# Holding back the row gathers of a local-attention layer until a later stack of the same round has landed

### What does this kernel compute?

```python
def _block_local_attn(q, k, v, window):          # window = 128
    B, H, T, D = q.shape
    ...
    k2 = jnp.concatenate([kp, kb], axis=3)        # the block before and the own block
    v2 = jnp.concatenate([vp, vb], axis=3)
    ...
    base = (j > i) & (j <= i + W)
    ...
    scores = jnp.einsum('bhnqd,bhnkd->bhnqk', qb, k2) * scale
    scores = jnp.where(mask[None, None], scores, jnp.asarray(-1e+30, scores.dtype))
    p = jax.nn.softmax(scores, axis=-1)
    out = jnp.einsum('bhnqk,bhnkd->bhnqd', p, v2)
```

### What does the change do?

One wait is added ahead of the gathers: on stack 3 of this round where the round has a back half (MAIN3), on stack 1 of this round in the first round (PRE3). The gathers of the expert layer's end (COMB) call the same function from elsewhere and are not touched.

```diff
                     pool.wait_ge(*parts_stored[i].at(l, it, 16))
                     fence(pool)
                 pool.wait_ge(*stack_ready(l, it, 2))
+                fence(pool)
+                pool.wait_ge(*stack_loaded[3 if BACK[l] else 1].at(l, it, 64))
                 fence(pool)
                 pool_gather_rows(pool, l, it)
             step.end()
```

### What did one profiled run look like?

The page is one execution under the profiler, slowest core; times in us unless marked ns, Lnnn a source line. Parts: engine busy times, 40 slices in busy tenths (PEclk is TensorE's granted clock), DMA queues, the critical chain, the costliest instruction groups (busy, mean ns, idle before and its releaser), DMA issues.

```text
span 3166.3 us, 50663 instructions
## 1 busy us (share of the span) xinstructions
PE 2889.6 (91%) x14374; PEld 1804.3 (57%) x14407; DVE 1867.4 (59%) x4502; ACT 1363.1 (43%) x1961; POOL 328.6 (10%) x353
## 2 busy tenths in 40 slices
PE   5999999999989888888879999989999599999998
PEld 2455545545544444444437777766666366666666
DVE  5656565665637777777737777762222555555552
ACT  1544453454343555555555444433233144444443
POOL 0000000000000000000021211121111311111110
PEclk7999999999996999999999999999999699999999
DMA  6423542553412212222114111132221443434440
GB/s 213 133 98 105 153 133 73 142 154 103 110 48 67 61 58 61 68 68 61 61 58 154 46 51 41 40 105 77 93 65 57 113 94 89 94 88 94 94 94 15
DMA packets 144299, 279.77 MB, mean 88 GB/s; under 512 B 22384, under 2 KB 80113, under 8 KB 134161
## 3 DMA queue, kind: packets, MB, share of 16 engines
q1 hardware_dynamic: 131760, 244.90, 26.9%
q0 software_dynamic: 10464, 28.59, 3.2%
q10 hardware_dynamic: 2016, 5.58, 0.5%
HBM read 179.31 MB, written 99.68 MB: 88 GB/s over the span
## 4 chain that ended last, share of the span: by engine, by line
PE 73%; DVE 11%; issue 5%; DMA 4%; ACT 3%; POOL 2%; SPq 1%; DVEq 0%; ACTq 0%; POOLq 0%
PE bank_u L559 7%; PE pair L599 5%; PE pair L543 5%; PE pair L700 4%; PE pair L1984 4%; PE bank L488 3%; DVE nmax L870 3%; PE pair L2900 3%; PE bank_m L2864 3%; PE bank L2425 3%; PE pair L744 3%; PE bank L2864 3%; PE bank L520 2%; PE pair L499 2%; PE pair L1406 2%
## 5 line engine op out<-in xcount | busy, mean ns | idle before, releaser
L776 ACT ACTIVATE probs<-pair 128x1024 f32<-128x1024 f32 x512 | 501.5, 1021 | 215.4 <-PE pair L543 214.2
L870 DVE TENSOR_REDUCE nmax<-bank 128x1 f32<-128x512 f32 x664 | 442.0, 685 | 214.0 <-PE bank L520 151.6
L870 DVE TENSOR_REDUCE nmax<-bank_m 128x1 f32<-128x512 f32 x360 | 246.6, 685 | 112.8 <-PE bank_m L520 66.0
L559 PE MATMUL bank_u<-probs,vext 128*32 128x512 f32 x2048 | 296.0, 652 | 0.6 <-ACT uraw L763 0.5
L520 PE MATMUL bank<-k_a,q_a 96*128 96x512 f32 x336 | 173.1, 550 | 19.7 <-DMA k_a<-parts_dram 15.9
L543 PE MATMUL pair<-q_a,k_a 98*128 98x512 f32 x512 | 172.9, 445 | 17.3 <-ACT probs L776 11.9
L2116 DVE CUSTOM_DVE_ANT_0 bank<-bank,mask_q 128x128 f32<-128x128 f32 (+1 forms) x320 | 118.5, 416 | 76.6 <-PE bank L1888 75.5
L543 PEld LDWEIGHTS pair<-q_a,k_a 98*128 98x128 f32 x512 | 90.7, 201 | 116.1 <-ACT probs L776 68.9
L2019 ACT ACTIVATE probs<-pair 128x896 f32<-128x896 f32 x128 | 115.2, 919 | 72.3 <-PE pair L1906 72.3
L1379 PE MATMUL bank<-k,q 62*128 62x512 f32 x302 | 114.8, 483 | 26.7 <-DVE nmax L870 26.7
L1984 PE MATMUL pair<-fc,hid 128*128 128x256 f32 x512 | 131.2, 382 | 6.0 <-ACT probs L2019 6.0
(11 more groups left out here) (430 smaller groups left out, 5839.1 us busy)
## 6 DMA issues: line engine op xcount, KB each, us to landing
parts_dram<-parts SPq DMA_DIRECT2D x64, 512.0 KB, 2.8
q_a<-parts_dram SPq DMA_DIRECT2D x31, 512.0 KB, 6.2
k_a<-parts_dram SPq DMA_DIRECT2D x31, 512.0 KB, 8.1
q<-parts_dram SPq DMA_DIRECT2D x97, 128.0 KB, 2.6
xs<-xres SPq DMA_DIRECT2D x24, 512.0 KB, 3.0
xl<-xs SPq DMA_DIRECT2D x24, 512.0 KB, 3.9
x_in<-xg SPq DMA_DIRECT2D x74, 128.0 KB, 2.0
yg_dram<-y_out POOLq DMA_DIRECT2D x72, 128.0 KB, 2.0
```

The lines of the kernel that those rows point to most:

```text
L559: ins = nc.tensor.matmul(bank_u[32 * h:32 * h + 32, :], vext[:, kt, kv(g, h), :], probs[:, kt % 2, h * SEQ:(h + 1) * SEQ], start=(kt == 0) ...
L776: nc.scalar.activation(probs[:, kt % 2, hp * 2 * SEQ:hp * 2 * SEQ + n], st.tile(l, name)[:, 0:n], ACT.Exp).then_inc(st.free["act"].sem, 1)
L870: nc.vector.tensor_reduce(nmax[:, g % 2, qt, h:h + 1], sc.tile(l, name)[:], AX, ALU.max, negate=True).then_inc(sc.free["dve"].sem, 1)
```

### How fast was the old version?

| | us |
|---|---|
| median of 3 runs | 3171.36 |
| lowest, highest | 3168.27, 3173.38 |
| profiled execution, its own time | 3168.03 |
| profiled execution, span in the trace | 3166.3 |
| TensorE busy (matmul) | 2889.6 (91% of the span) |
| VectorE busy | 1867.4 (59%) |
| ScalarE busy | 1363.1 (43%) |
| GpSimd busy | 328.6 (10%) |

### Did it help?

Run time went up by 0.59%.

The change made the kernel slower: 3189.22 us median (3181.05 to 3194.19, 9 runs) against 3169.40 us (3166.66 to 3173.38, 10 runs), ratio 1.0059 with a 95% interval of 1.0048 to 1.0070, which is +18.7 us (15.2 to 22.2). This ratio and those of the experiments are worked out from all the runs of both kernels and can differ a little from the quotient of the two medians. The forecast was 3178.3 us, at most 3185.5.

A forecast was written before the change was run, and what follows sets the result against it. TensorE paces the layer but hangs on data in the first round (key stack) and the MAIN3 rounds (VectorE's combine). 6 x 1.4 - 2 = +6.4 us, plus half a microsecond, gave 3178.3 us, range 3171.0 to 3185.5.

The forecast's parts named there:

- Late gathers end at the residual add and push the load of xl past the moment at which VectorE needs it, 1.4 us a round, six rounds, 8.4 us.: MAIN3 rounds: residual add queues behind late gathers, ends at 2776.8; xl lands at 2780.8, VectorE's copy starts 1.4 us later.
- VectorE has no slack there, so a round grows by about 1.4 us.: VectorE's combine in MAIN3 rounds: no slack, so each of six rounds grows by about 1.4 us (0.5 to 2.3).
- Half a microsecond for transfers that now share the DMA engines.: Transfers that now share the engines with the output store: half a microsecond added to the total.
- The first round gains 2 us, as its stack 1 lands sooner with the gathers held.: First round: TensorE's 5.40 us idle for stack 1 shrinks by 2 us, once, estimated between nothing and 5.40 us.
- Range and chances.: Whole kernel: 3171.0 to 3185.5 us; faster by over 0.2% 0.07, within 0.2% 0.38, slower by over 0.2% 0.55.

### Why the prediction had the right cause and too small a size

The main cause of the 18.7 us is GpSimd's queue. The change holds its eight gathers of expert rows back until the last of four key stacks (stack 3) has landed. Issuing them then keeps GpSimd busy for 10.9 us just where its next task, an addition into the residual (the residual add), is due. That add therefore ends late, only then may SyncE load the next base rows into the tile xl, and VectorE's combine, on which the round hangs, waits for them. Idle work of 10.8 us on GpSimd at the same place, with the gathers early, brought back 10.1 us (ratio 1.0032, 1.0021 to 1.0042) and waits for xl of 8.9 us against 9.1. Issuing two of the eight gathers early, with six still late, left no loss beyond the scatter (1.0002, 0.9991 to 1.0012), nor did holding all eight behind stack 2, the stack before (0.9992, 0.9983 to 1.0002). In both, a round took 81.1 us, as before the change.

Point by point:

- *Late gathers end at the residual add and push the load of xl past the moment at which VectorE needs it, 1.4 us a round, six rounds, 8.4 us.* Right, in mechanism and size. The trace has six waits of 1.41 to 1.62 us, 9.1 us in all. The steps came as reckoned: 10.90 us from the index copy ahead of the gathers to the add, 2.39 us for the add, 0.25 us to the issue of the load (0.3 was an estimate), 3.75 us for the load. The reckoning had GpSimd busy until 2774.4 us, where its own terms give 2763.3 + 10.9 = 2774.2; it names nothing for the 0.2 us, and the trace has 0.25 us between the landing of stack 3 and the index copy.
- *VectorE has no slack there, so a round grows by about 1.4 us.* This step failed: it took the growth of a round to be the wait alone. Rounds without a fall of the clock did grow by that, from 81.15 to 82.63 us. But the wait has a second price on TensorE, for which the sum had no term. TensorE stood idle for 1.31 to 1.68 us behind VectorE, and behind four of these six waits its granted clock fell from 2.4 to 1.2 GHz for a while, so that in one of them four matmuls took 3.61 us instead of 1.92. That cost 1.2 to 1.7 us each time, 6.2 us in the profiled execution, against none before. It does not need the late gathers: with idle work in their place the clock fell in three rounds. In the profiled executions of the six kernels whose waits for xl were absent or short (0.45 us on average), it fell at this place in none of 42 rounds. The Trainium skill, page "TensorE: Matmul & The Clock Gate", Part 1, says that throttled is the default state and that activity releases it. In the trace the lower clock did come behind idle time, and the full speed was back within the same stretch of the round (after the 3.61 us, four matmuls of the same shape took 1.98 us, as before the change). The same part says that the activity is watched in a free-running count, so that the point at which the clock changes depends on where in it the work falls. The trace is in line with this, as waits of 1.37 us stood ahead of a round with 1.00 and of one with 0.88 of the clock, but no run here isolates it.
- *Half a microsecond for transfers that now share the DMA engines.* Too small. In the last round TensorE waited 1.89 us for rows of maxima that SyncE stores and loads again. Between this store and the load 3.95 us passed instead of 1.68, while the gathers' transfers ran. With idle work in place of late gathers it was 1.70 us, and the wait was absent. A slow store alone does not bring the wait: with six late gathers 4.80 us passed, and no matmul waited. What else the wait needs stays open.
- *The first round gains 2 us, as its stack 1 lands sooner with the gathers held.* Open. With this part alone the ratio was 0.9992 (0.9983 to 1.0001), which allows a gain of up to 5 us and nothing. In the eight profiled executions, one of each kernel, the first round (from the layer's first L460 to the second) took 63.8, 66.5, 66.8 and 67.0 us with early gathers, and 65.9, 63.8, 64.2 and 64.0 us with held ones. The 65.9 is the change and the first 63.8 the kernel before, so the loss of 2.1 us between these two traces is within the scatter.
- *Range and chances.* Faster was rightly given a small chance. The range ended 3.7 us too low, because its upper end left room for a longer wait for xl and nothing for what a wait of this length does to TensorE's clock.

Against the forecast growth of 6.9 us (8.4 - 2 + 0.5), the trace adds 6.2 us for the clock, 0.7 us for the wait for xl and 1.4 us for the rows of maxima; the 2 us of gain are not shown. The sum of the three losses, 9.1 + 6.2 + 1.9 = 17.2 us, lies inside the measured 15.2 to 22.2.

Not fully settled is why the kernel with idle work lost only 10.1 us. In the two profiled executions everything behind the first round took 18.1 us more than before with the change and 13.2 us more with idle work. Of these 4.9 us, 1.9 are the wait for the rows of maxima and 1.7 the falls of the clock (three for 4.6 us instead of four for 6.2). The rest was not taken further, and how many falls the executions without a profile had is not known.

### What carries over to other kernels?

Before work is moved to a later place on an engine that looks idle (10% busy here), look for the next thing that this engine must do in time: the length of the whole queued block counts against the moment when that is due, even where the block's own results are needed much later. Here 9.65 us of occupancy were nearly free and 10.8 us cost 10 us, so the margin is to be read closely from the timeline. When a new wait of a microsecond or more reaches TensorE, allow in the range for a fall of its clock on top.

### What was not expected of the hardware?

- TensorE's clock fell behind waits as short as 1.31 us and stayed up behind one of 1.67 us, in rounds of identical work: four falls behind six waits after the change, three behind six (1.07 to 1.58 us) with nine additions on GpSimd, none where the waits for xl were 0.45 us on average.
- A store of 16 KB and what waits for it took 3.95 us instead of 1.68 while eight gathers of 128 rows were on their way, and 4.80 us beside six of them.
- TensorE's wait for the same key stack of the first round differed between executions by almost 3 us (5.08 to 7.92 us), with the gathers early (5.40 to 7.92) and with them held (5.08 to 7.61).
